# Slot projections in one step per tile, with the last sum and norm of the first expert layer and the first causal loads inside them

### Which function is being tuned?

```python
def pattention(x, K, V):
    a = softmax(256 ** -0.5 * einsum('btc,nc->btn', x, K), axis=-1)
    return einsum('btn,nc->btc', a, V)

def _L1_attn_ref(x, ...):
    h = layer_norm(x)
    k = pattention(h, kK, kV)
    q = pattention(h, qK, qV)
    v = pattention(h, vK, vV)
    o = causal_sdpa(to_heads(q), to_heads(k), to_heads(v))      # 16 heads of 16
    ...
x = _layernorm(x + _L0_ffn_ref(x, ...))          # experts of layer 0: sum, residual, norm
x = _layernorm(x + _L1_attn_ref(x, ...))
```

### Which lines change?

The sum, residual and norm of the first expert layer leave its block and go, pair by pair of tiles, into the slot projections. The second norm (that of the slot projections) is taken from the same moments. The six slot tables come in two arrays, whose loads are issued in the expert layer behind the first quarter of the sums. The slot projections lose their hardware loop: all 18 steps are written out, one per tile, each engine with a fixed order; the slot sums of a group are cut into six units over two alternating banks, put into later steps by a plan. The last subtraction of the splits goes from VectorE to GpSimd. The first three causal stacks (batch 0) are loaded inside the slot projections once two groups are stored, and the end of the block no longer waits for the last stores. Buffers that must now live across blocks are shared.

```diff
+def stack_quad(sp, wide, scratch, hand, q):
+    b, c, u = place_of(q)
+    qs, ks = stacks(wide)
+    for name, dst, parts in (("q", qs[q % SLOTS], QPART), ("k", ks[q % SLOTS], KPART)):
+        for r, part in enumerate(parts):
+            src = scratch[name][part].rearrange("c (u h d) (b t) -> d u h c b t", u=NU, h=Q4, b=B)
+            sp.dma_start(dst[r * DH:(r + 1) * DH, :, :], src[:, u, :, c, b, :]).then_inc(hand.stacked[q % SLOTS].sem, 16)
...
+        PLAN = {}
+        for g in range(NG - 1):
+            for i, (ahead, late) in enumerate(((5, 0), (5, 1), (6, 0), (7, 0), (7, 1), (8, 0))):
+                PLAN.setdefault((4 * g + ahead, late), []).append((g, i))
+        PLAN[T + 1, 0] = [(NG - 1, i) for i in range(NUN)]
+        STEPS = T + 2
...
         @block.sync
-            for n, name in enumerate(SETS):
-                sp.dma_start(kT[:, n, :, :], a[f"L1_attn_{name}K"].rearrange("(k p) n -> p k n", p=P)).then_inc(loaded.sem, 16)
-            for n, name in enumerate(SETS):
-                sp.dma_start(vals[:, n, :, :], a[f"L1_attn_{name}V"].rearrange("(k p) n -> p k n", p=P)).then_inc(loaded_v.sem, 16)
             sp.wait_ge(zeroed.sem, 1)
             clear(sp, zeros)
-            with sp.Fori(0, NG) as i:
+            for g in range(NG):
                 for n, name in enumerate(("q", "k")):
-                    sp.wait_ge(lo_out[n].sem, i + 1)
+                    sp.wait_ge(lo_out.sem, split_index(g, 2 * n + 1) + 1)
...
-            for n in range(2):
-                sp.wait_ge(stored[n].sem, 16 * NG)
+                if g == GB - 1:
+                    for n in range(2):
+                        sp.wait_ge(hand.stored[n].sem, 16 * GB)
+                    stack_quad(sp, wide, scratch, hand, 0)
+                if g == GB:
+                    stack_quad(sp, wide, scratch, hand, 1)
+                    stack_quad(sp, wide, scratch, hand, 2)
         @block.tensor
-            pipeline(pe, T, G, [(3, slots(0)), (1, score), (3, slots(1)), (0, turn_h), (2, turn), (3, slots(2))], back=4)
+            turns(-2)
+            turns(-1)
+            pe.wait_ge(hand.keys.sem, 16)
+            for s in range(STEPS):
+                if s < T:
+                    score(s)
+                for g, i in units(s, 0):
+                    unit(g, i)
+                if s <= T:
+                    turns(s)
+                for g, i in units(s, 1):
+                    unit(g, i)
         @block.scalar
-            pipeline(act, T, G, [(3, hi(0)), (1, exps), (3, mid(0)), (3, hi(1)), (0, h_copy), (3, mid(1)), (2, a_copy)], back=4)
+            for s in range(T + 1):
+                if s < T:
+                    exps(s)
+                for g, i in units(s, 0):
+                    hi(g, i)
+                turns_out(s)
+                for g, i in units(s, 1):
+                    hi(g, i)
+                for late in range(2):
+                    for g, i in units(s, late):
+                        mid(g, i)
+                for t in ((s, s + 1) if s % G == 0 else () if s % G == 1 else (s,)):
+                    if t < T:
+                        norm(t)
...
         @block.vector
-            pipeline(dve, T, G, [(5, last_of_group(values)), (3, normalise), (0, statistics), (1, norm_x), (4, rest(0)), (2, maximum),
-                                 (4, low(0)), (4, rest(1)), (4, low(1))], back=3)
+            combine(0)
+            combine(1)
+            norm_again(0)
+            norm_again(1)
+            for s in range(STEPS):
+                if s < T:
+                    maximum(s)
+                j = s // 2 + 2
+                if j < T // 2:
+                    if s % 2 == 0:
+                        combine(j)
+                    else:
+                        norm_again(j)
+                if s < T:
+                    normalise(s)
+                for late in range(2):
+                    for g, i in units(s, late):
+                        evict(g, i)
...
             def load(q):
-                if q >= SLOTS:
-                    sp.wait_ge(mixed.sem, (q - SLOTS + 1) * NGR)
+                sp.wait_ge(mixed.sem, (q - SLOTS + 1) * NGR)
+                if q == NU * DC:
+                    for n in range(2):
+                        sp.wait_ge(hand.stored[n].sem, 16 * NG)
...
-            for q in range(SLOTS):
-                load(q)
             for q in range(NQ):
                 lower(q)
...
             for g in range(NG):
                 sp.dma_start(y[:, own(g), :], sums[g * GT:(g + 1) * GT, :].rearrange("(t p) d -> p t d", p=P)).then_inc(summed[g].sem, 16)
+                if g == 0 and first:
+                    keys, values = slot_tables(W[:, EARLY:WORDS])
+                    sp.dma_start(keys, a["slot_keys"].rearrange("p s (k n) -> p s k n", k=DC)).then_inc(hand.keys.sem, 16)
+                    sp.dma_start(values, a["slot_values"].rearrange("p s (k n) -> p s k n", k=DC)).then_inc(hand.values.sem, 16)
...
-            for g in range(NG):
-                norm(g)
+            if not first:
+                for g in range(NG):
+                    norm(g)
```

More of the change, by code:

```diff
@@ L593, in cross_attention @@
         o = spare[:, words[0]:words[1]].rearrange("p (t d) -> p t d", t=T)
[L594 to L603, removed]
+        at = np.cumsum([0, 2 * NCH * P, 2 * D, 2 * D, B * D])
+        room = shared if first else spare[:, words[1]:words[2]]
+        assert at[-1] <= T * D
+        pT = room[:, at[0]:at[1]].rearrange("p (m c q) -> p m c q", m=2, c=NCH)
+        mixo = room[:, at[1]:at[2]].rearrange("p (m d) -> p m d", m=2)
+        oT = room[:, at[2]:at[3]].rearrange("p (m k q) -> p m k q", m=2, k=DC)
+        ctx = room[0:S2, at[3]:at[4]].rearrange("p (b d) -> p b d", b=B)
         xTg = pT[:, :, :, :].rearrange("p m c q -> p (m c q)")[:, 0:2 * DC * GT].rearrange("p (m k q) -> p m k q", m=2, k=DC)
@@ L1467, in _, with slot_tables, __init__, sig @@
                     lean_last(g)
-def slot_projections(nc, XE, ident, ps, a, scratch, v_all, spare, zeros, clear):
+def slot_tables(spare):
+    at = 2 * 3 * DC * GT
+    return [spare[:, at + n * 3 * DC * D:at + (n + 1) * 3 * DC * D].rearrange("p (s k n) -> p s k n", s=3, k=DC) for n in range(2)]
+class Handover:
+    def __init__(self, cx, nc):
+        def sig(name):
+            return Signal(cx, nc, "h_" + name)
+        self.summed = [sig(f"summed{g}") for g in range(NG)]
+        self.keys, self.values = sig("keys"), sig("values")
+        self.stored = [sig("stored_" + n) for n in ("q", "k")]
+        self.stacked = [sig(f"stacked{v}") for v in range(SLOTS)]
@@ new lines, with stacks, place_of @@
+Q4 = 4
+NU = HB // Q4
+SLOTS = 3
+QPART = (0, 0, 1, 1, 0, 2)
+KPART = (0, 1, 0, 1, 2, 0)
+NR = len(QPART) * DH
+def stacks(wide):
+    stack = wide[:, 0:SLOTS * 2 * Q4 * S // 2].bitcast(BF16).rearrange("p (v n h s) -> p v n h s", v=SLOTS, n=2, h=Q4)
+    return [[stack[:, v, n] for v in range(SLOTS)] for n in range(2)]
+def place_of(q):
+    return q // (NU * DC), q // NU % DC, q % NU
+def stack_quad(sp, wide, scratch, hand, q):
[5 more added lines that the diff above has]
+            sp.dma_start(dst[r * DH:(r + 1) * DH, :, :], src[:, u, :, c, b, :]).then_inc(hand.stacked[q % SLOTS].sem, 16)
@@ L1495, in sig @@
+        yvar, rstd = sb("d_yvar", [P, T, 2]), sb("d_rstd", [P, T, 2])
         def sig(name):
             return Signal(cx, nc, "d_" + name)
[L1497 to L1500, removed]
@@ new lines, in slot_projections, with reach, pair, bank_of @@
+        scored, maxed, exped, probed = (sig(n) for n in ("scored", "maxed", "exped", "probed"))
+        slotted, hi_out, evicted, mid_out, lo_out = (sig(n) for n in ("slotted", "hi_out", "evicted", "mid_out", "lo_out"))
+        block = cx.enter_context(nc.Block())
+        def reach(eng, signal, value):
+            if value > 0:
+                eng.wait_ge(signal.sem, value)
+        def pair(j):
+            return slice(2 * j, 2 * j + 2)
+        def bank_of(g, i):
+            return 6 + i % 2
@@ new lines, in split_index, with units, scores_of @@
+        def split_index(g, i):
+            return 4 * g + i
+        PLAN = {}
[4 more added lines that the diff above has]
+        STEPS = T + 2
+        def units(s, late):
+            return PLAN.get((s, late), [])
+        def scores_of(s):
+            return ps[:, 2 * (s % R):2 * (s % R) + 2, :].rearrange("p a n -> p (a n)")[:, 0:3 * N]
@@ L1529, in _, with power @@
             fill_zeros(pool, zeros).then_inc(zeroed.sem, 1)
[L1531 to L1538, removed]
+            def power(j):
+                pool.wait_ge(var.sem, j + 1)
+                pool.tensor_tensor(rstd[:, pair(j), :].rearrange("p t s -> p (t s)"), yvar[:, pair(j), :].rearrange("p t s -> p (t s)"), half[:, :], ALU.pow).then_inc(rs.sem, 1)
@@ new lines, in low @@
+            def low(g, i):
+                if UNITS[i][0] == "v":
+                    return
+                n, w = split_index(g, i), part["qk".index(UNITS[i][0])]
```

(177 more changed lines are left out.)

170 lines of the change are left out of this document (72 added, 98 removed).

### Where does the old version spend its time?

One profiled execution on the slowest core, in us unless ns is written; L12 is line 12 of the kernel. 1 busy time (PEld: TensorE's weight loads), 2 busy tenths in 40 slices (PEclk: granted clock), 3 DMA queues, 4 the chain that ended last, 5 costly groups with the idle time before them and its releaser, 6 DMA issues. The chain is left out here.

```text
span 1830.9 us, 29188 instructions
## 1 busy us (share of the span) xinstructions
PE 1531.4 (84%) x9966; PEld 1164.9 (64%) x9966; DVE 855.7 (47%) x2073; ACT 701.2 (38%) x1113; POOL 487.3 (27%) x500
## 2 busy tenths in 40 slices
PE   7679849999991677489999967998788679999993
PEld 5458839999991555234444335676577479999993
DVE  3548744434444345177766507444345624233332
ACT  2125423433432343116666642222266232344442
POOL 4558554222222000210000001112247415022222
PEclk9879959999996899759999989999889879999997
DMA  9590152222212931352252023000100032122224
GB/s 299 196 339 4 53 186 59 39 36 39 39 30 65 331 123 53 74 65 36 37 66 41 3 98 167 0 1 1 32 1 2 1 125 103 42 47 48 47 47 109
DMA packets 102947, 141.13 MB, mean 77 GB/s; under 512 B 11196, under 2 KB 91018, under 8 KB 100490
## 3 DMA queue, kind: packets, MB, share of 16 engines
q1 hardware_dynamic: 88506, 120.59, 23.3%
q0 software_dynamic: 14304, 18.75, 6.2%
HBM read 73.25 MB, written 66.06 MB: 76 GB/s over the span
## 5 line engine op out<-in xcount | busy, mean ns | idle before, releaser
L2379 PE MATMUL ps<-m_rowsT,m_enterw 128*128 128x128 f32 x2496 | 297.3, 278 | 4.5 <-DVE m_rowsT L2490 4.3
L2379 PEld LDWEIGHTS ps<-m_rowsT,m_enterw 128*128 128x128 f32 x2496 | 289.3, 193 | 17.7 <-DVE m_rowsT L2494 10.5
L2389 PE MATMUL ps<-experts_w,m_hid 128*128 (+1 forms) x1064 | 245.4, 379 | 2.1 <-DVE m_out L2527 1.3
L2315 POOL DMA_INDIRECT sums<-m_out,m_rows x78 | 121.1, 1552 | 406.4 <-DVE m_out L2527 213.8
L1923 ACT ACTIVATE experts_w<-ps 128x512 f32<-128x512 f32 (+1 forms) x304 | 167.8, 574 | 149.6 <-PE ps L1885 109.0
L1954 DVE TENSOR_REDUCE t_nm<-ps 128x1 f32<-128x1024 f32 (+7 forms) x176 | 177.4, 1028 | 82.8 <-PE ps L1854 81.0
L2389 PEld LDWEIGHTS ps<-experts_w,m_hid 128*128 128x128 f32 x1064 | 194.8, 190 | 25.5 <-issue 2.9
L2434 ACT ACTIVATE m_enterw<-experts_w 128x2048 f32 x78 | 148.3, 1903 | 22.2 <-issue 20.3
L2512 DVE TENSOR_TENSOR m_hid<-ps,m_gate 128x512 f32<-128x512 f32 x55 | 38.0, 691 | 192.2 <-ACT m_gate L2443 192.1
L1853 PE MATMUL ps<-experts_w 96*128 96x512 bf16 (+3 forms) x384 | 108.5, 362 | 21.6 <-DMA experts_w<-k_parts 17.4
L1882 PE MATMUL ps<-experts_w 98*128 98x512 bf16 (+3 forms) x384 | 114.7, 333 | 6.4 <-ACT experts_w L1923 4.3
(11 more groups left out here) (411 smaller groups left out, 2714.3 us busy)
## 6 DMA issues: line engine op xcount, KB each, us to landing
queue_rows<-zeros SPq DMA_DIRECT2D x8, 2080.0 KB, 18.3
queue_rows<-zeros_again SPq DMA_DIRECT2D x8, 2080.0 KB, 19.0
experts_w<-in_w_L SPq DMA_DIRECT2D x8, 2048.0 KB, 18.0
experts_w<-in_w_L SPq DMA_DIRECT2D x9, 1536.0 KB, 17.1
m_rows<-queue_rows SPq DMA_DIRECT2D x78, 130.0 KB, 2.1
experts_w<-q_parts SPq DMA_DIRECT2D x48, 128.0 KB, 4.8
experts_w<-k_parts SPq DMA_DIRECT2D x48, 128.0 KB, 7.5
m_enterw<-sums SPq DMA_DIRECT2D x8, 512.0 KB, 5.7
```

The lines of the kernel that those rows point to most:

```text
L2315: pool.indirect_dma_start(sums, bass.IndirectOffsetOnAxis(ap=rows[:, r % NB, :].bitcast(U32)[:, D:D + 1], axis=0), out[:, (lead + r) % 3, ...
L2379: last = nc.tensor.matmul(ps[:, 2 + 2 * m + c // 4, (c % 4) * P:(c % 4 + 1) * P], entering, row, start=(k == 0), stop=(k == DC - 1))
L2389: last = nc.tensor.matmul(ps[:, 1, 0:D], hid[:, n % 2, c * P:(c + 1) * P], leaving, start=(c == 0), stop=(c == FC - 1))
```

### How long did it take before?

| | |
|---|---|
| time, median of 3 runs | 1830.2 us (1828.55 to 1835.98) |
| the profiled execution: its own time, its span | 1832.65 us, 1830.9 us |
| busy: TensorE, VectorE, ScalarE, GpSimd | 1531.4, 855.7, 701.2, 487.3 us |
| in 605 to 745 us (140 us): TensorE, VectorE, ScalarE | 104.5, 64.3, 51.2 us; granted clock 0.88 to 0.89 |
| transposes of one tile: 6 of the probabilities, 2 of the normed rows | 0.82 us, 0.38 us |
| 16 maxima, 16 multiplications by the reciprocal total | 0.96 us each |
| wait of ScalarE's exponents for the maxima | 61.1 us in 16 waits |
| last scatter of the expert layer issued, GpSimd's masks made | 560.1 us, 767.4 us |

### What was expected?

A chain of three phases with barriers, every microsecond on the path: front 17 us earlier, middle 134 us instead of 162, end about 8 us of 17; first causal piece 54 us earlier, later stages unchanged, so 1776 us, range 1760 to 1798.

### Did it help?

The edit saved 4.9% of the run time.

| | before | after |
|---|---|---|
| time, median of 4 runs | 1831.86 us | 1743.44 us (1739.9 to 1744.64) |
| ratio after to before | | 0.9506, 95% interval 0.9488 to 0.9524 |
| the profiled execution: its own time, its span | 1832.65 us, 1830.9 us | 1742.59 us, 1740.7 us |
| front: issue of the load of the sums to the first slot scores | 35.4 us | 13.6 us |
| middle: first slot scores to the end of the last slot sum on TensorE | 161.9 us | 103.8 us |

The change is faster by 4.9% (88.4 us between the medians). The three stretches lose 21.8, 58.2 and 11.9 us, 91.9 us together, and what lies behind them is unchanged. The spans of the two profiled executions differ by 90.2 us, since the load of the sums is issued 1.4 us later in the second.

What follows compares the result with a forecast made beforehand.

Steps and rivals of the forecast that it cites:

- the three places: Stretch from load of sums to first causal piece: front 17 us earlier, middle 134 instead of 162, end about 8 of 17.
- the middle's sum, 134 us: Slot projections, first scores to last slot sum: 109 us of TensorE work plus 25 us, 134 us instead of 162.
- The second term: Middle: 25 us added for waits, cold clock and last group.
- The first term: Middle: TensorE at full clock, scores and transposes 16 x 4.1 plus slot sums 4 x 11.1, 109 us.
- VectorE takes on sums and norms and stays under TensorE: Middle: VectorE takes on some 2 us a tile, yet stays near 5 us a tile, under TensorE.
- The front, 17 us forecast: Before first slot score: only two pairs of tiles summed and normed ahead, one barrier; score at about 582 us, 17 earlier.
- The end, 9 us forecast: Before first causal piece: stacks already there, barrier and masks leave about 8 us of the 17.
- The way to slower: Middle: engines stay at 10.1 us a tile, sums and norms add 2 to 3 each; about 1845 us, chance 0.03 slower.

### Why the time fell by more than was forecast

The forecast was 1776 us, 54 us earlier at the first causal piece; the time was 1743.4 us and the first piece came 92 us sooner after the load of the sums. The direction and the three places were right, and the sizes were short at each, above all in the middle.

**Main cause.** The middle of the slot projections, from the first scores to the last slot sum, fell from 161.9 to 103.8 us, 58 of the 92 us, and most of this fall comes from the order in which the engines take the work. Before, the scores of a tile needed a copy of its transposed rows that stood on ScalarE behind the exponents of the tile before, and these waited for that tile's maximum and scores: score, maximum, exponents, copy, score, 5.7 us a step at full clock where TensorE has 3.5 us of work. After, rows are transposed two tiles ahead and the slot sums of a group lie in between in six pieces. With rows transposed one tile ahead, the sums of a group in one block, and VectorE's sums and norms of later tiles behind the softmax, and all else of the change kept, the middle took 153.3 us, 49.5 us more, and the kernel 47 us more. Alone the three cost 14, 14 and 1.5 us (the last within the uncertainty): each hides part of the others, since spread sums cover the wait that a short look-ahead opens. How the 58 us divide among these steps is not shown: before, 16.7 of the 41.4 us in which TensorE was idle were waits for that copy and 18.6 us were waits ahead of slot sums, while the kernel with the three put back waited 25.5 and 5.9 us for these. ScalarE takes its instructions in the order in which they stand: in the kernel with the three put back, the copy of rows transposed by 598.95 us began at 600.47, as the last exponent ended. The Trainium skill, Perfetto Trace Analysis, section Tensor Engine Instruction (MATMUL, LD_WEIGHTS), says that ScalarE, VectorE and GpSimd are strictly first in, first out; the trace agrees with these two numbers.

**The clock goes with the waits.** Of the 49.5 us that these three cost together in the middle, 30.9 us is idle time of TensorE and 18.6 us is more busy time for the same matmuls: the granted clock of the stretch was 0.89 instead of 0.98. There TensorE waited about 2 us in most steps, and seven of the sixteen runs of twelve score matmuls took 4.5 us, in part at 1.2 GHz (granted clock 0.61), instead of 2.9 us; in the changed kernel, without these waits, all but the first took 2.75 us, at 2.4 GHz. The forecast took the matmuls at full clock, and called all that lay above them before, 53 us, waiting for a result just asked for. In the kernel before TensorE was idle for 41.4 us of the middle, and the matmuls were busy for 20.5 us more than after the change, at a granted clock of 0.88 instead of 0.98. That part was clock, and it came back together with the waits.

**Where the forecast failed: the middle's sum, 134 us where 103.8 was measured.** It consisted of 109 us of matmuls and 25 us of waits, cold clock and last group. The second term failed most. TensorE's work by start to start is 16 x 3.47 + 24 x 1.72 = 97 us, so all waits, the cold first step and the last group's chain came to 7 us, not 25: the order leaves almost no wait (3.8 us idle in the stretch). The first term (written as 16 x 4.1 + 4 x 11.1, which is 110; with the unrounded rows it is 109) was 12 us too high, since it added the busy time of each run of matmuls. That time has a tail under which the next run has begun: 2.75 us of scores from one start to the next are 2.59, a set of sums of 3.70 us is two units of 1.72. The Trainium skill, TensorE: Matmul & The Clock Gate, section Step-by-step: what each phase is for, says that the drain of one matmul lies over the fill of the next, so the spacing is shorter than the latency of a single one; the trace agrees in the spacing, with 0.82 us shown for six transposes and the next run starting 0.66 us after their start; the drain itself is not in the rows.

**VectorE takes on sums and norms and stays under TensorE.** This held: it was busy for 66.0 us of the middle, 4.1 us a tile where about 5 were expected. With its sums and norms moved behind the softmax the middle took 5.0 us more in one execution, and the time of the kernel did not change by anything that could be told from noise.

**The front, 17 us forecast, 21.8 measured.** The mechanism held: with all 16 tiles summed ahead of the first scores it took 27.2 us instead of 13.6, and the kernel 13 us more. The term was 5 us short because what is left there, the issue, a barrier, the sums and norms of the first tiles and their transposes, took 13.6 us and not the 18 estimated.

**The end, 9 us forecast, 11.9 measured.** The mechanism held: with the stacks loaded in the causal attention again, the first piece waited 10.6 us longer and the kernel took 14 us more. Barrier and masks left 5.5 us, not 8.

**The way to slower** (the old step of 10.1 us stays, with the sums on top) did not come about, since that step was in large part waits and lost clock, which the new order takes away. Even with the three put back and the sums on top, the middle took 153.3 us, 9.6 us a tile, and not 12 to 13.

### What carries over to other kernels?

In a software pipeline of in-order engines, follow one value around the circle before summing busy times: a copy needed by the next tile that stands behind this tile's softmax ties the two tiles together. Look further ahead with the operand that needs no softmax, and lay independent matmuls between a request and its use; the two must be judged together, as each hides the lack of the other. For a floor of TensorE, take the distance from start to start of a dense stretch, at full clock.

### What did the runs show of the hardware that was not expected?

How much of a wait's price is clock was not expected: with 30.9 us more idle time in the middle, the same 446 matmuls were busy for 118.6 us instead of 100.0, in the kernel with the short look-ahead, the unspread sums and the moved norms together; so each microsecond waited came with another 0.6 us of busy time on average, at a lower granted clock (0.89 instead of 0.98). With rows transposed one tile ahead and nothing else changed it was 0.65 us (11.0 us idle, 7.2 us busy more), with the slot sums of a group in one block alone 0.56 us (8.8 and 4.9 us).
